# Graph layer on one core: row search over two banks, early node blocks, shorter gather lead, statistics ahead of a product

## What was changed

- The search keeps two banks for each counting engine, so a product waits for the count two before it; products of zeros (ten, on a cleared mask) run on TensorE ahead of it, the check of the sorted order is done before the counts, and the first transposes come after pair 7 of the counts rather than ahead of it.
- The first four node blocks are loaded in the prologue; after that the load runs three blocks ahead, not two, issued at another place of ScalarE's slot.
- Gathers run 3 blocks ahead, not 7.
- Offsets are loaded into registers for four node blocks at a time, not two; from slot 10 on the harmonics are issued by ScalarE, not SyncE.
- On VectorE the statistics of a node block come before the second product, not after it.

```diff
 LAG = 7
 WINS = 4
 XB = 8
+AHEAD = 3
+OFFS = 4
+HT_ACT = 10
 PE_TILES = 4
 STORED = 1
+WARM = 10
 ROW = P + 1
 TERMS = 5
 COEF = 10
...
         edges, upto, sel = (search[:, i * NB * NO:(i + 1) * NB * NO].rearrange("p (b o) -> p b o", b=NB)
                             for i in range(3))
         cut = sb("cut", [P, NB])
-        less = sb("less", [P, DC])
-        sign = sb("sign", [P, DC])
+        less = sb("less", [P, 2, DC])
+        sign = sb("sign", [P, 2, DC])
         inrow = sb("inrow", [P, NB])
         full = sb("full", [P, NB])
         lo_f = sb("lo_f", [P, NB])
...
             nc.vector.tensor_tensor(hp[2][:, PIECES[i]], ha[:, PIECES[i]], hp[1][:, PIECES[i]],
                                     ALU.subtract).then_inc(s_hl, 1)
 
-        def row_ps(odd):
-
-            return agg_ps[0:NO, 0:OT // 2, :] if odd else agg_ps[0:NO, OT // 2:OT, :]
+        def row_ps(odd, i):
+
+            if odd:
+                bank = agg_ps[0:NO, (i % 2) * (OT // 2):(i % 2 + 1) * (OT // 2), :]
+                return bank.rearrange("p j f -> p (j f)")
+            return c_ps[1][0:NO, i % 2, :]
+
+        def warm_pe(pe):
+
+
+            pe.wait_ge(s_warm, 1)
+            zeros = mask[:, 0, :, :].rearrange("p j f -> p (j f)")
+            for _ in range(WARM):
+                nc.tensor.matmul(mt_ps[:, :], zeros[:, 0:P], zeros, start=True, stop=True)
 
         def rows_pe(pe, pairs):
 
...
                     if odd and i == NP:
                         continue
                     if odd:
-                        need(pe, s_cv, i)
+                        need(pe, s_cv, i - 1)
                     else:
-                        need(pe, s_ca, i)
+                        need(pe, s_ca, i - 1)
                     pe.wait_ge(s_sel, 1)
                     pe.wait_ge(s_iota, 1)
-                    nc.tensor.matmul(row_ps(odd).rearrange("p j f -> p (j f)")[:, 0:DC + 1],
+                    nc.tensor.matmul(row_ps(odd, i)[:, 0:DC + 1],
                                      sel[0:DK, i if odd else NP + i, :], dhf[0:DK, :], start=True,
                                      stop=True).then_inc(s_gr, 1)
 
...
             dve.wait_ge(s_iota, 2)
             for i in pairs:
                 dve.wait_ge(s_gr, 2 * i + 1)
-                rows = row_ps(True).rearrange("p j f -> p (j f)")
-                v.tensor_scalar(less[0:NO, :], rows[:, 0:DC], cut[0:NO, i:i + 1], 0.0, ALU.is_lt, ALU.add,
+                rows = row_ps(True, i)
+                v.tensor_scalar(less[0:NO, i % 2, :], rows[:, 0:DC], cut[0:NO, i:i + 1], 0.0, ALU.is_lt, ALU.add,
                                 accum_out=inrow[0:NO, i:i + 1])
                 v.tensor_copy(full[0:NO, i:i + 1], rows[:, DC:DC + 1]).then_inc(s_cv, 1)
 
...
             act.wait_ge(s_iota, 2)
             for i in pairs:
                 act.wait_ge(s_gr, 2 * i + 2 if i < NP else 2 * NP + 1)
-                rows, c = row_ps(False).rearrange("p j f -> p (j f)"), NP + i
-                nc.scalar.activation(sign[0:NO, :], rows[:, 0:DC], ACT.Sign, bias=cut[0:NO, c:c + 1], scale=-1.0,
+                rows, c = row_ps(False, i), NP + i
+                nc.scalar.activation(sign[0:NO, i % 2, :], rows[:, 0:DC], ACT.Sign, bias=cut[0:NO, c:c + 1], scale=-1.0,
                                      accum_out=inrow[0:NO, c:c + 1])
                 nc.scalar.copy(full[0:NO, c:c + 1], rows[:, DC:DC + 1]).then_inc(s_ca, 1)
 
...
             v.memset(dh[0:1, 0:1], -1).then_inc(s_dz, 1)
             v.memset(src_tab[:, E_FULL * QT:NQ * QT], 0)
             v.memset(dst_tab[:, E_FULL * QT:NQ * QT], NO_NODE).then_inc(s_tz, 1)
+            v.memset(mask[:, 0, :, :], 0.0).then_inc(s_warm, 1)
             v.memset(gsel_sb[:, :], 0.0)
             v.memset(ht[:, :], 0.0).then_inc(s_hz, 1)
             v.memset(win[:, 0, 0, :], -1.0).then_inc(s_pad, 1)
...
                 pool.wait_ge(s_win[w], 16 * NP * ((o + 1) // WINS + 1))
                 nc.gpsimd.tensor_tensor(dloc[0:NR, hn, :], win[0:NR, w, :, P], node_base[0:NR, first:first + OT],
                                         ALU.subtract).then_inc(s_dl, 1)
-            if q + XB - 1 < NQ:
-                pool_gather(pool, q + XB - 1)
+            if q + AHEAD < NQ:
+                pool_gather(pool, q + AHEAD)
 
         def pe_transpose(pe, q0, s):
 
...
             node = nodes and exists(at, s - LAG, NO)
             if at + s == 0:
                 pe_coef(pe, 0, 0, (2,))
+                pe.wait_ge(s_ca, NP + 1)
                 pe_coef(pe, 0, 0, (0, 1))
             if exists(at, s - 1, NQ):
 
...
                 product(2, 1)
             if norm:
                 ln_shift(dve, o % 2, o - 2)
-            if edge:
-                product(0, 2)
             if stats:
 
                 if PE_TILES < OT:
...
                 if PE_TILES:
                     dve.wait_ge(s_y, o)
                 ln_stats(y[:, y1, :, :], p % 2, range(OT)).then_inc(s_st, 1)
+            if edge:
+                product(0, 2)
             if stats:
                 ln_parts(dve, p % 2, p)
             if edge:
...
             act.wait_ge(s_xt, q0 + s + 1)
             nc.scalar.copy(xts[:, side(s), :], xt_ps[:, :]).then_inc(s_xtc, 1)
 
+        def nodes_act(act, n):
+
+            xo = n % WINS
+            act.dma_start(xn[:, xo * OT:(xo + 1) * OT, :].rearrange("p j d -> p (j d)"),
+                          nodes_in[n * P:(n + 1) * P, :]).then_inc(s_xn[xo], 16)
+
         def act_slot(act, q0, s, at, nodes):
             q = q0 + s
             o = q - LAG
...
                     act.wait_ge(s_agg, 2 * p + 1 + j // (OT // 2))
                     last = nc.scalar.copy(y[:, y1, j:end, :], agg_ps[:, j:end, :])
                 last.then_inc(s_y, 1)
-            if nodes and exists(at, s - LAG + 2, NO):
-
-                xo = (o + 2) % WINS
-                if PE_TILES:
-                    need(act, s_agg, 2 * o - 2)
-                if PE_TILES < OT:
-                    need(act, s_yv, o - 1)
-                act.dma_start(xn[:, xo * OT:(xo + 1) * OT, :].rearrange("p j d -> p (j d)"),
-                              nodes_in[(o + 2) * P:(o + 3) * P, :]).then_inc(s_xn[xo], 16)
             if norm:
 
                 if n2 >= WINS:
...
                 need(act, s_m, q - 1)
                 act.wait_ge(s_mt, q)
                 nc.scalar.copy(mts[:, :], mt_ps[:, :]).then_inc(s_mtc, 1)
+            if nodes and exists(at, s - LAG + 3, NO) and o >= 1:
+
+                if PE_TILES:
+                    act.wait_ge(s_agg, 2 * o)
+                if PE_TILES < OT:
+                    act.wait_ge(s_yv, o)
+                nodes_act(act, o + 3)
             if nodes and exists(at, s - LAG - 3, NO):
 
                 y3 = (o - 3) % WINS
...
                 act.wait_ge(s_mc, q - 1)
                 act.dma_start(msg_d[bass.ds(rows, QE), :].rearrange("(p t) d -> p (t d)", t=QT),
                               mrow[:, h, :, :].rearrange("p t d -> p (t d)")).then_inc(s_ms[h], 16)
+            if exists(at, s + 3, NQ) and s % 2 and q >= HT_ACT:
+                harmonics_in(act, q + 3)
             if norm:
                 ln_apply(on[:, y2, :, :], y[:, y2, :, :], o % 2, range(3, OT)).then_inc(s_norm, 1)
             if exists(at, s + 1, NQ):
...
             o = q - LAG
             if nodes and exists(at, s - LAG + 3, NO):
                 w = (o + 3) % WINS
-                if (o + 3) % 2 == 0:
+                if (o + 3) % OFFS == 0:
                     _, los[:] = nc.values_load_multi_w_load_instructions(
-                        lo_row[0:1, (o + 3) * NP:(o + 5) * NP], engines=[mybir.EngineType.SP], min_val=0,
+                        lo_row[0:1, (o + 3) * NP:min(o + 3 + OFFS, NO) * NP], engines=[mybir.EngineType.SP], min_val=0,
                         max_val=N_EDGES, skip_runtime_bounds_check_because="a sum of a histogram of N_EDGES edges")
-                first = (o + 3) % 2 * NP
+                first = (o + 3) % OFFS * NP
 
                 for t in (q - 3, q - 4):
                     sp.wait_ge(s_ms[t % 2], 16 * (min(t, NQ - 2 + t % 2) // 2 + 1))
...
                     else:
                         sp.dma_start(win[0:WE, w, 2 * i:2 * i + 2, :],
                                      rows.rearrange("(t p) d -> p t d", p=WE)).then_inc(s_win[w], 16)
-            if exists(at, s + 3, NQ) and s % 2:
+            if exists(at, s + 3, NQ) and s % 2 and q < HT_ACT:
                 harmonics_in(sp, q + 3)
             if q in (2, 3, 5, 6):
                 harmonics_sp(sp, (2, 3, 5, 6).index(q) + 1)
...
             prologue_pool(pool)
             pool_gather(pool, 0)
             tables_pool(pool)
-            for q in range(1, XB - 1):
+            for q in range(1, AHEAD):
                 pool_gather(pool, q)
             straight(pool, pool_slot, False, 0, SHARED)
 
...
             prologue_dma_act(act)
             high_act(act, 0)
             middle_act(act, 0)
-            count_act(act, range(0, NP - 1))
+            for n in range(WINS):
```

(17 more changed lines are left out.)

## The program it belongs to

```python
i, j = edge_index[0], edge_index[1]              # src, dst
summand = _tensor_product(x[i], edge_attr, [w0, w1, w2, w3, w4])
out = jax.ops.segment_sum(summand, j, num_segments=x.shape[0])
out = out / float(np.sqrt(NUM_NEIGHBORS))
x = _layernorm(x + out, axis=-1)                 # (x - mean) / sqrt(var + 1e-5)
```

## Where the time went without the edit

| | before |
|---|---|
| time, median of 3 | 732.7 us |
| profiled execution: its time / its span | 730.76 us / 729.0 us |
| VectorE busy | 638.5 us (88%) |
| TensorE matmul busy | 614.8 us (84%) |
| ScalarE busy | 568.3 us (78%) |
| GpSimd busy | 429.5 us (59%) |
| DMA bytes, mean rate | 216.81 MB, 297 GB/s |
| packets under 512 B / all | 25,039 / 175,153 |
| shares of the chain that ended last | VectorE 26%, SyncE's queue 23%, issue 19%, DMA 15%, GpSimd 7%, TensorE 6% |

### Its profile

How to read it: one execution, slowest core, us unless ns; L and a number is a source line. 1 busy time by engine, 2 the same in 40 slices (tenths; PEclk the granted TensorE clock), 3 DMA queues, 4 the chain that set the end, 5 groups by cost and what they waited for, 6 DMA issues and landing times.

```text
span 729.0 us, 20787 instructions
## 1 busy us (share of the span) xinstructions
PE 614.8 (84%) x5922; PEld 283.3 (39%) x6016; DVE 638.5 (88%) x1925; ACT 568.3 (78%) x1411; POOL 429.5 (59%) x502
## 2 busy tenths in 40 slices
PE   2877699999998898899889898889889998899662
PEld 0223344444444443344344444444334443444331
DVE  4586599999999999899999999899989998999663
ACT  1444188888888888788888888888888887888766
POOL 7777876565676666666666666576656765500000
PEclk9999799999999999999999999999999999999855
DMA  6248899999999999999999999999999999999983
GB/s 197 74 118 250 271 260 327 327 336 327 324 329 330 317 322 322 310 332 330 313 337 341 321 337 321 340 309 333 328 315 329 347 318 318 327 312 288 290 251 119
DMA packets 175153, 216.81 MB, mean 297 GB/s; under 512 B 25039, under 2 KB 129396, under 8 KB 175031
## 3 DMA queue, kind: packets, MB, share of 16 engines
q10 hardware_dynamic: 42785, 129.03, 49.1%
q1 hardware_dynamic: 119702, 60.65, 31.6%
q0 software_dynamic: 12544, 25.72, 12.5%
HBM read 134.82 MB, written 80.41 MB: 295 GB/s over the span
## 4 chain that ended last, share of the span: by engine, by line
DVE 26%; SPq 23%; issue 19%; DMA 15%; POOL 7%; PE 6%; ACT 2%; ACTq 0%; POOLq 0%; another core or an unknown queue 0%; DVEq 0%
SPq L825 20%; DVE prod L687 10%; DMA win<-msg_scratch 8%; DVE st L615 8%; POOL xg L500 7%; DMA msg_scratch<-mrow 5%; SPq L814 3%; DVE ha_y L697 2%; PE c_ps L541 2%; ACT search_on L655 1%; PE mt_ps L588 1%; DVE rstd L640 1%; PE mt_ps L591 1%; DVE nmr L645 1%; DVE both L623 1%
## 5 line engine op out<-in xcount | busy, mean ns | idle before, releaser
L500 POOL DMA_INDIRECT xg<-x,src_tab x392 | 405.5, 1034 | 130.8 <-issue 127.3
L655 ACT ACTIVATE search_on<-ha_y,nmr,rstd 128x128 f32<-128x128 f32 x784 | 322.2, 482 | 59.8 <-DVE nmr L645 58.5
L687 DVE TENSOR_TENSOR prod<-xts,c_ps 128x1024 f32<-128x1024 f32 (+1 forms) x294 | 299.4, 1024 | 3.5 <-PE c_ps L541 3.0
L541 PE MATMUL c_ps<-ht,gsel_sb 128*128 128x512 bf16 x396 | 120.2, 385 | 66.9 <-DVE prod L687 63.6
L615 DVE BATCH_NORM_STATS2 st<-ha_y 128x6 f32<-128x128 f32 x784 | 160.7, 279 | 0.0
L557 PEld LDWEIGHTS agg_ps<-win,mask 64*64 64x64 f32 x3136 | 89.5, 138 | 79.5 <-issue 79.5
L572 PE MATMUL agg_ps<-xn,cst_sb 128*128 128x512 f32 x196 | 107.2, 630 | 12.8 <-ACT ha_y L759 12.8
L557 PE MATMUL agg_ps<-win,mask 64*64 64x128 f32 x3136 | 114.2, 285 | 0.0
L514 POOL TENSOR_TENSOR dloc<-win,node_base 128x8 f32<-128x8 f32 x98 | 20.6, 210 | 148.6 <-DMA win<-msg_scratch 146.1
L588 PE MATMUL mt_ps<-prod,w_sb 128*32 128x512 f32 x784 | 105.3, 609 | 2.4 <-DVE prod L687 2.4
L729 DVE TENSOR_TENSOR mask<-iota_f,dloc 128x512 f32<-128x512 f32 x98 | 67.4, 688 | 42.6 <-POOL dloc L514 22.1
(11 more groups left out here) (70 smaller groups left out, 310.0 us busy)
## 6 DMA issues: line engine op xcount, KB each, us to landing
win<-msg_scratch SPq DMA_DIRECT2D x784, 64.5 KB
xn<-nodes_in ACTq DMA_DIRECT2D x98, 512.0 KB
out<-search_on ACTq DMA_DIRECT2D x98, 512.0 KB
msg_scratch<-mrow ACTq DMA_DIRECT2D x98, 258.0 KB
xg<-x,src_tab POOLq DMA_INDIRECT x392
ht<-harm_scratch SPq DMA_DIRECT2D x48, 60.0 KB
harm_scratch<-hp SPq DMA_DIRECT2D x6, 250.0 KB
harm_scratch<-hp SPq DMA_DIRECT2D x6, 200.0 KB
```

The costliest lines, as they stand in the source:

```text
L500: pool.indirect_dma_start(out=xg[:, b, t, :], out_offset=None, in_=x[:, :], in_offset=bass.IndirectOffsetOnAxis(ap=src_tab[:, c:c + 1], ax ...
L541: last = nc.tensor.matmul(pair[:, i, :], gsel_sb[:, c * P:(c + 1) * P], ht[:, s % WINS * QE:(s % WINS + 1) * QE], start=True, stop=True)
L655: last = nc.scalar.activation(ot[:, j, :], yt[:, j, :], ACT.Identity, bias=nmr[:, sl, j:j + 1], scale=rstd[:, sl, j:j + 1])
L687: v.tensor_tensor(prod[:, h, c:c + n, :], xts[:, h, :].unsqueeze(1).to_broadcast([P, n, QE]), pair[:, 0:n, :], ALU.mult).then_inc(s_prod, 1)
```

## A guess before measuring

DMA engines and VectorE were taken to bound 140 to 690 us, order of work the start. 732.7 - 5 (search) - 9 (first `dloc`) = 718.7 us, less 1 or 2 for SyncE and the node block: 717 us, range 705 to 728.

## Timing with the edit

Change in run time: +7.5%.

The changed kernel takes 787.01 us, the median of four runs (782.67 to 803.46), against 730.76 us for the kernel before, now the median of four; the ratio is 1.0747 with a 95% interval of 1.0677 to 1.0817. One of the four, 803.46 us, was a slow run and is left out of the ratio. The profiled execution has a span of 785.1 us.

A forecast was written before the change was run, and what follows sets the result against it.

The forecast's parts named there:

- The start: From 20 to 60 us, DMA engines mostly idle, order of work sets the time: 5 us from the search, 9 us from `dloc`.
- the search on two banks: Search from 14.04 to 32.86 us: TensorE runs through without waiting turns on one bank, about 13 us and a last count; 5 us.
- a first `dloc` on GpSimd: Before the first mask at 78.75 us: four gathered blocks fewer to issue first, so `dloc` comes when the window lands; 9 us.
- the middle, from 140 to 690 us: Same bytes and VectorE work, so shorter SyncE queue and earlier statistics win little; 1 or 2 us with the extra node block.
- The DMA engines are busy all the time: From 140 to 690 us all sixteen DMA engines are always busy, taken as a bound beside VectorE at 94%.
- The way to the other side: Gathers wait behind `dloc` and land late, a quarter microsecond in each of 98 slots: 742 us; chance of slower 0.06.

## Review

### Why the prediction was wrong

**The main cause.** The change moved ScalarE's load of a node block from the copy of the aggregates to a place right ahead of the output and message stores, and that made the kernel slower. With that load alone put back to its old place, two blocks ahead in place of three, the kernel took 716.6 us in place of 787.0 (one run); with the harmonics on SyncE in both, the same edit brought 760.7 down to 710.5 us. At the old place the issue, 0.35 us, runs while ScalarE's datapath still has the copy of the aggregates to do, and about 0.6 us of waiting for VectorE's `nmr`, the shift of the normalisation, follow anyway. At the new place it opens a row of three issues, four in odd slots, ahead of the last five normalisations, for which nothing else is missing (the first three of the same block have run on the same inputs): ScalarE's mean gap there grew from nothing to 0.28 us in even and 2.08 us in odd slots. Between the run with the load put back (0 and 0.93 us) and the changed kernel, the gap grew by 0.72 us on the mean of the two parities, and the mean slot by 0.72 us too (6.48 to 7.20). That the two agree may be chance, as the gap alone is no price: with the load at its old place, the harmonics on ScalarE opened 0.43 us more of it on the mean for 0.05 us of slot. The copy of transposed rows and `std`, the rows' deviation, come after the five in order, and VectorE, which before had waited for ScalarE's `std` 2.6 us in all, waited 103.9 us. Between the first and the last use of `std` VectorE stood 115.1 us in place of 36.0, 102.4 us of it for `std`. The load's own wait, for the sums of a block, is not the cause: at its new place it was issued, and the issue over, before the copy ahead of the last five had ended (by 0.68 us at the median).

**The start was predicted rightly.** It was to win 5 us by the search on two banks, with products of zeros ahead of it, and 9 us by a first `dloc` on GpSimd, from which VectorE makes the first mask, that no longer stands behind 21 us of gathers: 14 us. The search ended 5.6 us earlier (27.27 against 32.86), and the first mask started 15.3 us earlier (63.49 against 78.75), which is these 5.6 us and the 9.63 us that VectorE no longer stood ahead of it. Over half of the search's gain came in its first three counts, 2.57 and 2.27 us apart before and 0.63 and 1.09 us now; no run tells the products of zeros from the second bank there, or takes the other parts of the start one by one. With harmonics and node load put back and all else kept, the kernel took 710.5 us; its slots are then those of the kernel before (6.43 us against 6.46), so its gain of 20 us is mostly the start.

**The step that failed** was the middle, from 140 to 690 us: the same bytes and the same VectorE work, so little to win there, and a gain of 1 or 2 us allowed for a lighter SyncE and the extra node block. Nothing was charged for the issues that ScalarE had to make at other places. The slots between the first and the last `rstd` cost 71.8 us more (698.7 against 626.9 us). The first `rstd` came 15.7 us earlier, and 730.8 - 15.7 + 71.8 is 786.9 us; the two profiled executions took 730.8 and 786.8 us.

**"The DMA engines are busy all the time" did not show the bound that it was taken for.** They were 1.01 busy at 324 GB/s before, and 0.97 busy at 293 GB/s after: the busy share hardly fell while the bytes fell by a tenth. Whether 324 GB/s was all that they could carry is not shown; with the load and the harmonics put back they moved 327.

**The way to the other side** that was named, gathers that land too late for a lead of three blocks (742 us), was the wrong one: two kernels with that lead took 710.5 and 716.6 us.

**The harmonics on ScalarE** are the smaller part when taken off it, and their price depends on what stands ahead of them. In the kernel before they cost 15 us (746.8 against 731.9 us, run together); in the changed kernel 26 us with the node load at its new place (787.0 against 760.7) and 6 us with it at the old one (716.6 against 710.5). Put at the end of ScalarE's slot, with the node load still at its new place, they left 738.9 us (one run), their issue down from a median of 1.18 to 0.39 us. That is 48 us back, more than the 26 us that SyncE brought, so the two moves do not add up: putting back the node load brought 70 us, putting the harmonics last 48, and undoing both, with the harmonics on SyncE, 76.5. That fits a row of issues that either edit breaks up, but why SyncE brought less than the end of the slot is not shown.

The Trainium skill, "DMA: Bandwidth & Descriptors", section "Issuing engines are not separate DMA queues", says that issuing from several engines only saves the time on the sequencer to initiate a DMA, "which is usually small relative to the DMA itself". For the node load this trace agrees: its issue took 0.35 us at the median, and it landed 5.3 us after it. But the place of that issue decided here, and for a harmonics load, 60 KB, the issue alone held ScalarE's queue for 1.18 us at the median. The Trainium skill's "Perfetto Trace Analysis", section "DMA Instruction — HWDGE (DVE, Sync)", says that such a row covers a wait for the descriptor generator and its use, not the data's movement; that fits a row that grew with what was issued just before it, but no run here tells the wait from the use.

**What stays open.** With the harmonics on SyncE and the node load at its new place (760.7 us), the gaps of 0.34 and 0.58 us would add up to about 45 us over 97 slots, near the 50 us that the place costs there. But VectorE hardly waits for them: between 140 and 640 us it stood 12.9 us for `std` (4.4 with the load at its old place) and 44.6 us ahead of the mask (22.9). Each of those 46 masks began 0.09 us after GpSimd's `dloc` had ended, so that VectorE stood for `dloc`, and `dloc` needs the windows; the chain of waits runs through SyncE and the DMA engines (35% and 23%):

```profile
DVE mask L747 <- issue: 44.6, 46, 3.6
DVE rstd L658 <- ACT std L669: 12.9, 21, 2.6
```

In that stretch the chain goes nine times through a message store that lands 6.3 us after its issue on average, and eight times through one of 4.0 us with the load at its old place; in the kernel before it goes seven times through one of 5.0 us. A store that lands late behind 512 KB more in its queue, with windows that wait for it, is a possible second way to lose; it is argued from these rows, not shown, and SyncE itself stood only 7.9 us for stores there (0.6 with the load at its old place). With the harmonics on ScalarE, putting the store ahead of the node load gave back only 7 us (780.0). The node load's old place with a lead of three blocks was not tried either: both runs that put it back also cut its lead to two, so that place and lead are told apart by the rows on ScalarE alone.

### What to carry to other kernels

A DMA issue is work of the engine whose queue it stands in. Put it where that engine's datapath still has work in hand or waits anyway, apart from its other issues, and behind the work that others wait for; read its cost from the queue's rows and from the gap in front of the next instruction, not from its 0.35 us elsewhere. When a change moves issues between queues, add up the in-order chain of each issuing engine before calling the rest of the slot unchanged, and don't take a DMA busy share near 1 for the bound.

### What the runs showed of the hardware

The same issue takes very different times. The output's takes 0.34 us (0.38 at most) when no issue of its queue ends just ahead of it, and 0.45 us at the median and up to 1.66 right behind the node load; the node load's takes 0.35 us when first in the row and 0.68 behind the message store; the harmonics' takes 0.39 to 1.18 us at the median by its place and by what was issued ahead of it. In all these kernels, from 140 to 640 us, no issue of ScalarE's queue that began within 0.15 us of the end of the one before it took less than 0.39 us. SyncE's issues by themselves don't explain it: as the first of the row in the changed kernel the node load never took over 0.38 us in 68 slots, while SyncE issued windows in the same stretch (545 of them); and with the load put back to its old place all 75 ran beside an issue of SyncE and took 0.39 us at most.

Where a gap is really a row of issues, the profile's releaser is misleading: the same gap ahead of the last five normalisations was put down to a product of TensorE, to "remote" or to "issue".
